# Second FFN product by Strassen's algorithm over chunk pairs, with the sums on VectorE and GpSimd

## What was changed

The 32 chunks are taken in 16 pairs. For a pair the rounded hidden rows are a 2x2 block matrix (two chunks of 128 tokens by two halves of 2048 hidden columns), and the weights are one of 2x2 (two halves of the hidden columns by two halves of 512 outputs). The second FFN product is then formed from seven block products (Winograd's form of Strassen's algorithm) of 16 matmuls of 128x512 each, where it took 128 matmuls for two chunks. All sums are of integers, which the formats hold exactly.

- The four sums of weight blocks are made on GpSimd during the attention, as the weights are rounded, and stored as fp8; seven weight blocks are loaded where there were four quarters of one matrix.
- The four sums of hidden blocks are made on VectorE, in f16, on the transposed tiles.
- Products share PSUM banks; ScalarE copies partial sums from one bank to another three times a pair (`snap`); VectorE takes the results out in six operations of 128x512.
- The residual is added on GpSimd, from a second load of the row; the input row of the FFN and the residual have buffers of their own.
- The variance of the hidden row takes three small operations where it took seven; the rounded hidden values are made plain integers in place, in f16.
- The products of a pair stand 10 to 17 blocks behind the pair's first block of the first product.

```diff
-    F2 = [pt(p2, "F2a", [128, 1024]), pt(p2, "F2b", [128, 1024])]
+    XP = [pt(p2, "XP%d" % i, [128, 512]) for i in range(4)]
...
-    w2r = sb2("w2r", [128, 32 * D], F8)
+    wb = [None] * 7
+    for blk in (0, 1, 5, 4):
+        wb[blk] = sb2("wb%d" % blk, [128, 16 * 512], F8)
...
+    M1, M2, M6, M5, M7, M3, M4 = range(7)
+    W_OF = (0, 1, 5, 4, 6, 2, 3)
+
+    BEHIND = (10, 11, 13, 14, 15, 16, 17)
+    LAST = 144 - 128
+
+    def products(n):
+        return [(p, k) for k in range(7) for p in [(n - BEHIND[k]) // 8]
+                if (n - BEHIND[k]) % 8 == 0 and 0 <= p < NP]
...
+    def operand(p, k):
+        return hT[SLOTS[p][(0, 1, 4, 0, 2, 1, 3)[k]]]
...
+    def pieces(n):
+        out = []
+        for off, some in ((6, ((), (0,))), (7, ((0,), (1, 2))), (8, ((1, 2), (3,))), (9, ((3,), ()))):
+            d = (n - off) // 4
+            if (n - off) % 4 == 0 and 0 <= d < NTT:
+                out += [(d, b) for b in some[d % 2]]
+        return sorted(out)
...
+        def put_sums(i):
+            q.wait_ge(tq_ready, i + 1)
+            q.dma_start(qw2_s[:, 3:7, i, :], tq[i % 2][:].rearrange("p (s n) -> p s n", s=4)
+                        ).then_inc(tq_st[i % 2], 16)
...
+        load_w2(6)
+        load_w2(2)
+        load_w2(3)
+        load_xi(3)
+        for i in range(2):
+            q.wait_ge(x2_st[i], 16 * (NTT // 2))
...
+        def sum_tiles(i):
+            t = tq[i % 2]
+            w0, w1 = wqo[(2 * i) % 4], wqo[(2 * i + 1) % 4]
+            q.wait_ge(fw_q, 34 + 2 * i)
+            if i >= 2:
+                q.wait_ge(tq_st[i % 2], 16 * (i // 2))
+            step(q.tensor_tensor(t[:, 1536:2048], w1[:, 512:1024], w0[:, 512:1024], ALU.subtract,
+                                 saturate=False))
+            L.settle()
+            step(q.tensor_tensor(t[:, 1024:1536], t[:, 1536:2048], w0[:, 0:512], ALU.add,
+                                 saturate=False))
+            L.settle()
+            step(q.tensor_tensor(t[:, 0:512], w1[:, 0:512], t[:, 1024:1536], ALU.subtract,
+                                 saturate=False))
+            L.done(q.tensor_tensor(t[:, 512:1024], w0[:, 512:1024], w0[:, 0:512], ALU.subtract,
+                                 saturate=False),
+                   tq_ready)
+
+        def add_out(c):
+            q.wait_ge(ny_done, c + 1)
+            q.wait_ge(xr_in[c % XR], 16 * (c // XR + 1))
+            q.tensor_tensor(xr[c % XR][:], xr[c % XR][:], fout[c % 2][:], ALU.add
+                            ).then_inc(y_ready, 1)
...
+            if c % 2 == 0 and p >= 1:
+                if c < NTT:
+                    q.wait_ge(add_go, p)
+                add_out(2 * p - 2)
+                add_out(2 * p - 1)
...
-        def ffn2(d, b):
-            if b == 0 and d > 1:
-                e.wait_ge(f2_free, d - 1)
-            if d == 0:
-                e.wait_ge(w2_in[b], 16)
-                e.wait_ge(x2_ready, NTT)
-            e.wait_ge(qht_in[b], 16 * (d + 1))
-            for k8 in range(8):
-                kc = b * 8 + k8
-                for eh in range(2):
-                    i = e.matmul(F2[d % 2][:, eh * 512:(eh + 1) * 512],
-                                 qhfm[:, kc * 128:(kc + 1) * 128],
-                                 w2r[:, kc * D + eh * 512:kc * D + (eh + 1) * 512],
-                                 start=(kc == 0), stop=(kc == 31))
-            i.then_inc(f2_blk, 1)
...
+        def product(p, k):
+            bank = XP[BANKS[p][(0, 1, 0, 2, 0, 3, 1)[k]]]
+            if p == 0:
+                e.wait_ge(w2_in[W_OF[k]], 16)
+            if k == M1:
+                for b in range(2):
+                    e.wait_ge(qht_in[b], 16 * (p + 1))
+                if p:
+                    e.wait_ge(f2_out, 5 * (p - 1) + 2)
+            if k == M2:
+                for b in range(2, 4):
+                    e.wait_ge(qht_in[b], 16 * (p + 1))
+                e.wait_ge(snap_done, 3 * p + 1)
+            if k == M6:
+                e.wait_ge(s_ready, 4 * p + 2)
+            if k == M5:
+                e.wait_ge(s_ready, 4 * p + 3)
+                if p:
+                    e.wait_ge(f2_out, 5 * (p - 1) + 4)
+            if k == M7:
+                e.wait_ge(snap_done, 3 * p + 2)
+            if k == M3:
+                e.wait_ge(s_ready, 4 * p + 4)
+            if k == M4:
+                e.wait_ge(snap_done, 3 * p + 3)
+            for kc in range(16):
+                i = e.matmul(bank[:], operand(p, k)[:, kc * 128:(kc + 1) * 128],
+                             wb[W_OF[k]][:, kc * 512:(kc + 1) * 512],
+                             start=(kc == 0 and k in (M1, M5)), stop=(kc == 15),
+                             skip_group_check=True)
+            i.then_inc(f2_prod, 1)
+
+        for n in range(4 * NTT + LAST):
             if 1 <= n < 4 * NTT:
                 ffn1(n // 4, n % 4)
-            if n >= LAG_F:
-                ffn2((n - LAG_F) // 4, (n - LAG_F) % 4)
+            if n == 9:
+                open_banks()
+            for (p, k) in products(n):
+                product(p, k)
...
+            step(e.tensor_reduce(sm2[:, 0:2], gst[:, s0:s0 + 10].rearrange("p (g x) -> p g x", g=2),
+                                 AX.X, ALU.add))
+            L.settle()
+            step(e.tensor_scalar(sm2[:, 0:2], sm2[:, 0:2], 1.0 / HID, None, ALU.mult))
+            L.settle()
+            L.done(e.scalar_tensor_tensor(sm2[:, 2:3], sm2[:, 0:1], sm2[:, 0:1], sm2[:, 1:2],
+                                          ALU.mult, ALU.subtract, reverse1=True), v2_ready)
...
+        def left_sums_a(p):
+
+            a1, a2, b1, b2, s2 = [hT[i][:] for i in SLOTS[p]]
+            for b in range(2):
+                e.wait_ge(qht_in[4 + b], 16 * (p + 1))
+            L.done(e.tensor_tensor(b1, a1, b1, ALU.subtract), s_ready)
+            for b in range(2, 4):
+                e.wait_ge(qht_in[4 + b], 16 * (p + 1))
+            if p:
+                e.wait_ge(f2_prod, 7 * (p - 1) + 7)
+            L.settle()
+            L.done(e.tensor_tensor(s2, b2, b1, ALU.subtract), s_ready)
+
+        def left_sums_b(p):
+
+            a1, a2, b1, b2, s2 = [hT[i][:] for i in SLOTS[p]]
+            e.wait_ge(f2_prod, 7 * p + 2)
+            L.settle()
+            L.done(e.tensor_tensor(a1, a1, s2, ALU.add), s_ready)
+            L.done(e.tensor_tensor(a2, a2, s2, ALU.subtract), s_ready)
+
+        def c2_of(c):
+            return c2col[:, c % 4:c % 4 + 1]
+
+        def empty_ca1(p):
+            e.wait_ge(f2_prod, 7 * p + 2)
+            if p:
+                e.wait_ge(y_ready, 2 * p - 1)
+            L.done(e.scalar_tensor_tensor(fout[0][:, 0:512], XP[BANKS[p][1]][:], c2_of(2 * p),
+                                          b2x[:, 0:512], ALU.mult, ALU.add), f2_out)
...
+        def empty_m5(p):
+            e.wait_ge(f2_prod, 7 * p + 4)
+            if p:
+                e.wait_ge(y_ready, 2 * p)
+            step(e.scalar_tensor_tensor(fout[0][:, 512:1024], XP[BANKS[p][2]][:], c2_of(2 * p),
+                                        b2x[:, 512:1024], ALU.mult, ALU.add))
+            L.done(e.scalar_tensor_tensor(fout[1][:, 512:1024], XP[BANKS[p][2]][:],
+                                          c2_of(2 * p + 1), b2x[:, 512:1024],
+                                          ALU.mult, ALU.add), f2_out)
+
+        def empty_ca2(p):
+            fo = fout[0][:, 512:1024]
+            e.wait_ge(f2_prod, 7 * p + 6)
+            L.settle()
+            L.done(e.scalar_tensor_tensor(fo, XP[BANKS[p][3]][:], c2_of(2 * p), fo,
+                                          ALU.mult, ALU.add), f2_out)
+
+        def empty_b(p):
+            fo = fout[1][:, 512:1024]
+            e.wait_ge(f2_prod, 7 * p + 7)
+            L.done(e.scalar_tensor_tensor(fo, XP[BANKS[p][0]][:], c2_of(2 * p + 1), fo,
+                                          ALU.mult, ALU.add), f2_out)
+            L.done(e.scalar_tensor_tensor(fout[1][:, 0:512], XP[BANKS[p][1]][:], c2_of(2 * p + 1),
+                                          b2x[:, 0:512], ALU.mult, ALU.add), f2_out)

...
-        def add_out(c):
-            xs = xq[:, (c % XB) * D:(c % XB + 1) * D]
-            e.wait_ge(ny_done, c + 1)
-            L.done(e.tensor_tensor(xs, xs, fout[c % 2][:], ALU.add), y_ready)
...
+            even, p = c % 2 == 0, (c - 2) // 2
+            if c == 2:
+                e.wait_ge(bias_in, 16)
+            if even and p >= 1:
+                norm_out_a(2 * p - 2)
+                empty_b(p - 1)
+                norm_out_m(2 * p - 2)
+                norm_out_a(2 * p - 1)
             if c + 2 < NTT:
                 norm_in_b(c + 2)
                 quant_in(c + 2)
+            if even and p >= 1:
+                norm_out_m(2 * p - 1)
             if c + 3 < NTT:
                 norm_in_a(c + 3)
-            if c == 2:
-                e.wait_ge(bias_in, 16)
-            if 2 <= c < NTT + 2:
-                norm_out_a(c - 2)
-                norm_out_m(c - 2)
+            if not even and 0 <= p < NP:
```

(129 more changed lines are left out.)

184 lines of the change are left out of this document (112 added, 72 removed).

## What the kernel has to compute

```python
x = x + layernorm(attn(layernorm(x)))     # attn: 16 heads, gated linear recurrence, then Wo
x = x + layernorm(ffn(x))                 # D = 1024, HID = 4096

def ffn(x):
    h = layernorm(x, ln1_w, ln1_b)
    h = bitlinear(h, w1, b1)              # x rounded to 8-bit integers per token, w to -1, 0, 1
    h = gelu(h)
    h = layernorm(h, ln2_w, ln2_b)
    return bitlinear(h, w2, b2)

def bitlinear(x, w, b):
    sx = 127 / max|x| (per token);  sw = 1 / mean|w|
    qx = clip(round(x * sx), -128, 127);  qw = clip(round(w * sw), -1, 1)
    return (qx @ qw.T) / (sx * sw) + b
```

## Baseline

| | us |
|---|---|
| three timed runs | 1664.74, 1672.51, 1745.62 |
| median | 1672.51 |
| span of the profiled execution, slowest core | 1661.1 |
| busy: TensorE, VectorE, ScalarE, GpSimd | 1488.8, 1272.0, 1279.0, 231.4 |

### One profiled run, no edit

How to read it: one execution, slowest core, us unless ns; L and a number is a source line. 1 busy time by engine, 2 the same in 40 slices (tenths; PEclk the granted TensorE clock), 3 DMA queues, 4 the chain that set the end, 5 groups by cost and what they waited for, 6 DMA issues and landing times.

```text
span 1661.1 us, 30781 instructions; the slowest of 8 cores (1649.5 to 1661.1 us)
## 1 busy us (share of the span) xinstructions
PE 1488.8 (90%) x9510; PEld 799.3 (48%) x9510; DVE 1272.0 (77%) x2089; ACT 1279.0 (77%) x2066; POOL 231.4 (14%) x283
## 2 busy tenths in 40 slices
PE   2689898989988998467999999999999999999995
PEld 1456565656655665332444444444444444444442
DVE  3578787877888887476778787878787878787754
ACT  3678878888988887448788787878787878787871
POOL 1122222222222222100010101010101010101000
PEclk9889999999999999778999999999999999999998
DMA  8878898888999989864343434343333343434323
GB/s 269 268 241 278 280 306 282 280 281 264 280 306 296 273 270 278 265 238 134 57 90 83 89 83 89 83 89 83 90 83 93 80 87 86 93 80 86 76 64 77
DMA packets 238066, 283.75 MB, mean 171 GB/s; under 512 B 178224, under 2 KB 187072, under 8 KB 232400
## 3 DMA queue, kind: packets, MB, share of 16 engines
q1 hardware_dynamic: 231104, 243.97, 52.5%
q0 software_dynamic: 6800, 37.80, 7.6%
HBM read 197.35 MB, written 42.51 MB: 144 GB/s over the span
## 4 chain that ended last, share of the span: by engine, by line
PE 55%; DVE 15%; ACT 10%; DMA 9%; issue 7%; POOL 1%; DVEq 1%; SPq 1%; ACTq 0%; POOLq 0%
PE F2b L890 13%; PE F1a L806 13%; PE F2a L890 13%; PE F1b L806 12%; ACT s_E L1421 4%; DMA s_E<-lts 2%; DMA qw2s<-s_wqo 2%; DVE s_ksm L965 2%; DMA lts<-s_ltp 1%; DVE s_Ab L1016 1%; ACT s_wst L1376 1%; DVE s_ssq L963 1%; DVE s_wqo L1067 1%; PE KO L765 1%; PE KO L670 1%
## 5 line engine op out<-in xcount | busy, mean ns | idle before, releaser
L890 PE MATMUL F2a<-s_w2r,s_qhfm 128*128 128x512 fp8e4 x1024 | 235.0, 384 | 7.6 <-DMA s_qhfm<-s_uh 7.6
L806 PE MATMUL F1b<-s_w1r,s_qxfm 128*128 128x512 fp8e4 x1024 | 233.9, 382 | 4.7 <-ACT F1b L1459 4.7
L890 PE MATMUL F2b<-s_w2r,s_qhfm 128*128 128x512 fp8e4 x1024 | 232.7, 381 | 4.8 <-DMA s_qhfm<-s_uh 4.8
L806 PE MATMUL F1a<-s_w1r,s_qxfm 128*128 128x512 fp8e4 x1024 | 231.5, 379 | 1.9 <-DMA s_qxfm<-s_xu 1.9
L1421 ACT ACTIVATE s_E<-s_E,s_ebias 128x128 f32<-128x128 f32 x512 | 154.6, 390 | 12.9 <-POOL s_E L575 12.9
L890 PEld LDWEIGHTS F2a<-s_w2r,s_qhfm 128*128 128x128 bf16 x1024 | 100.9, 99 | 132.0 <-issue 13.7
L1598 ACT ACTIVATE s_uh<-s_gel,s_mmagic 128x1024 bf16<-128x1024 f16 x128 | 145.3, 1137 | 22.6 <-DVE s_gel L1147 22.6
L806 PEld LDWEIGHTS F1b<-s_w1r,s_qxfm 128*128 128x128 bf16 x1024 | 100.6, 98 | 127.9 <-issue 8.9
L890 PEld LDWEIGHTS F2b<-s_w2r,s_qhfm 128*128 128x128 bf16 x1024 | 100.7, 98 | 127.0 <-issue 7.6
L806 PEld LDWEIGHTS F1a<-s_w1r,s_qxfm 128*128 128x128 bf16 x1024 | 100.0, 98 | 122.9 <-issue 2.4
L1583 ACT ACTIVATE s_gel<-F1a,s_c1col 128x1024 f16<-128x1024 f32 x64 | 71.3, 1113 | 100.3 <-PE F1a L806 100.1
(11 more groups left out here) (175 smaller groups left out, 2674.8 us busy)
## 6 DMA issues: line engine op xcount, KB each, us to landing
s_E<-lts POOLq DMA_DIRECT2D x32, 1024.0 KB, 11.5
s_wst<-w1T SPq DMA_DIRECT2D x64, 512.0 KB, 9.2
s_wst<-w2T SPq DMA_DIRECT2D x64, 512.0 KB, 8.4
s_xin<-x SPq DMA_DIRECT2D x32, 512.0 KB, 10.1
s_Pb<-pts SPq DMA_DIRECT2D x64, 256.0 KB, 9.9
s_xres<-x SPq DMA_DIRECT2D x32, 512.0 KB, 10.9
x2s<-s_xres SPq DMA_DIRECT2D x32, 512.0 KB, 9.6
s_xq<-x2s SPq DMA_DIRECT2D x32, 512.0 KB, 4.2
```

What stands on the lines that cost most here:

```text
L806: i = e.matmul(out, qxfm[c % 2][:, kc * 128:(kc + 1) * 128], w1r[:, lo:lo + 512], start=False, stop=(kc == 7), skip_group_check=True)
L890: i = e.matmul(F2[d % 2][:, eh * 512:(eh + 1) * 512], qhfm[:, kc * 128:(kc + 1) * 128], w2r[:, kc * D + eh * 512:kc * D + (eh + 1) * 512], ...
```

## Timing with the edit

The edit cost 6.5% of the run time.

The changed kernel takes 1774.7 us (median) where the kernel before takes 1664.8 on the same chip: ratio 1.0653, 95% interval 1.0618 to 1.0688. It is slower by 6.5%. Ratios and intervals here are of fast runs alone: some executions of either kernel are some per cent longer (1745.62 us once before; 1798.37 once after, with a lower granted clock on the cores of one die) and stay out of them.

The account below looks back on a forecast made before the run. VectorE was to become the bound at 54.4 us a pair, gaining some 10 us in all; against this about +9 us at the end and 3 us in attention gave no real change: 1669 us, range 1635 to 1702.

Parts of the forecast that it names:

- TensorE's saving, capped by VectorE: FFN pairs: TensorE falls from 55.1 to 51.6 us, but VectorE binds at 54.4, gaining 0.7 a pair, some 10 in all.
- +9 us at the end: End of kernel: last five products follow the last chunk's sums, and a slower engine adds the residual; about +9 us.
- +3 us in attention: Attention stage: the weight sums on GpSimd may cost 3 us.
- the two engines, VectorE and GpSimd, hindering each other: FFN pairs: GpSimd and VectorE slow each other; a residual addition might cost VectorE up to 2.0 us.
- its pessimistic case: FFN pairs: each loses 2 to 3 us to hindrance and products waiting for sums; 1710 us; slower overall 0.20.
- The step on VectorE's load: FFN pairs: VectorE's work goes from 52 to 54.4 us a pair, so it becomes the bound instead of TensorE.

## Review

### Why the prediction was wrong

The prediction was 1669 us and no real change; measured were 1774.7 us, against 1664.8 before. It summed four terms: TensorE's saving, capped by VectorE at 0.7 us a pair or 10 us in all; +9 us at the end; +3 us in attention; and nothing for the two engines, VectorE and GpSimd, hindering each other. That last term was the step that failed most; losses of about 100 us in all were left out of the sum or set too small. (Its terms come to +2 us, which gives 1667 and not 1669; that decides nothing.)

**Main cause: GpSimd's residual additions stand VectorE still, about 54 us.** The prediction saw that the two engines hinder each other and that an addition might cost VectorE up to 2 us, but put this among its risks and added nothing for it; its pessimistic case, 1710 us, had 2 to 3 us a pair. The trace shows the price was paid in full. Of a pair's two additions, one lengthened the bias addition of an even chunk from 2.29 us to 4.25, and the other fell on a scaling (1.35 us, 3.28 where it was hit) or on the multiplication behind it, whose means over the chunks rose by 0.48 and 0.46 us. That is 2 x 0.94 + 1.96 = 3.8 us of VectorE in a pair, to take 2.45 us of additions off it. With nothing altered but the moment of the two additions, so that they run beside a reduction of 4.42 us, which they do not lengthen, the kernel took 1721.0 us: 54 us less than the changed kernel, and a pair 54.5 us instead of 57.9.

TensorE's granted clock is no second cause of this part. It was 0.97 from 1000 to 1600 us, where it was 1.00 before, but in these 600 us VectorE waited 1.2 us for ScalarE and not at all for TensorE, so VectorE's own program set the length of a pair. With the additions moved, the clock was 1.00 again.

The Trainium skill, "SBUF — State Buffer", section "SBUF: two separate sides", says that the port pair VectorE and GpSimd share is an exclusive lock held for a whole instruction, taken by VectorE in a two-port mode or with two inputs in SBUF. The trace agrees: the f16 scaling and bias addition were stretched by 1.93 and 1.96 us, and the reduction, of one input, stayed at 4420 ns.

**The step on VectorE's load was right.** It said that VectorE's order, and not TensorE, would bind a pair at 54.4 us, as four sums and six exits from PSUM eat most of the saved matmuls. Once the additions were out of the way, a pair took 54.5 us, and VectorE waited for other engines only 14 of 600 us, all for GpSimd's powers, while TensorE stood still for 33. So seven products for eight were worth 844.3 us against 854.0 for this stretch, 10 us, where TensorE alone could have given 53 (3.4 us in each of 15.5 pairs). With three of the four sums cut to a sixty-fourth of their width a pair took 52.9 us.

**Attention, forecast +3 us, lost 27.** Only the sums themselves had been thought of. Sums of weight blocks cut to 32 columns of 512, in 14 of 16 slices, brought back just 8 to 14 us (759.4 us, where four kernels with full sums have 767 to 774). Without sums and stores the last row of attention left VectorE at 739.2 us (740.1 before, 767.4 in the changed kernel). With the stores alone, and no engine waiting for their buffers, it left at 740.7. So the stores by themselves are nearly free in attention; the rest goes with the sums and with what waits around them. GpSimd takes its work in order, has two buffers for sums, and stands still until a store has landed (9.5 to 22.4 us by core, and 28.7 to 44.7 with the narrow sums), with the next mask of attention behind it. Who pays is shown by ScalarE's groups from 500 to 780 us. In the changed kernel:

```profile
L1652 ACT ACTIVATE s_E<-s_E,s_ebias 128x128 f32<-128x128 f32 x160 | 48.2, 387 | 44.9 <-POOL s_E L677 44.9
```

In the kernel before, and with the sums cut to 32 columns:

```profile
L1421 ACT ACTIVATE s_E<-s_E,s_ebias 128x128 f32<-128x128 f32 x165 | 49.8, 389 | 6.6 <-POOL s_E L575 6.6
...
L1653 ACT ACTIVATE s_E<-s_E,s_ebias 128x128 f32<-128x128 f32 x176 | 53.0, 386 | 29.1 <-POOL s_E L677 29.1
```

With the stores alone:

```profile
L1650 ACT ACTIVATE s_E<-s_E,s_ebias 128x128 f32<-128x128 f32 x168 | 50.6, 387 | 6.1 <-POOL s_E L679 6.1
```

ScalarE's wait for the mask is 44.9 us in the changed kernel, 6.6 before, and 29.1 and 6.1 in the two runs (one core each; over the eight cores 39.1 to 44.9, 5.0 to 6.6, 25.9 to 35.0 and 4.9 to 6.2). How the 19 us that the narrow sums left are divided is not shown: their own 25 us on GpSimd, its wait for the stores, its wait of 8 us for VectorE's rounded tile, and VectorE's wait for GpSimd before it may reuse that tile all left together. A run with full sums and more buffers was not made.

**The passage from attention to the FFN was not in the sum; it lost 13 us.** Three additional weight blocks, 1 MB each, and a wait for the last stores stood ahead of the transpose of chunk 1 in the DMA queue. The chain of waits of the changed kernel (what ended last, followed back to what released it):

```profile
by line: DMA x2s<-s_xres 27.3%; PE F1a L944 24.4%; DMA s_qxfm<-s_xu 16.8%; PE KO L903 5.8%; PE F1b L944 5.8%; issue 4.6%; ACT s_junk L1823 2.2%; DVE s_xres L1100 2.2%; ACT F1a L1690 2.0%; ACT s_gel L1816 1.8%; ACT s_xu L1679 1.7%; DVE s_bns
...
796.22 10.10 DMA s_qxfm<-s_xu
```

The store took 16.41 us, and the transpose behind it 10.10. It looked as if the wait was the cause, but moving the wait alone left this stretch at 39.6 us: the transpose was issued 3 us sooner after the last row and took 17.12 us, behind the same loads. With the three loads behind it as well, in the kernel without weight sums and their stores, it took 6.95 us, and the stretch 26.0 us, as before; with the stores back the stretch took 29.3. So some 10 of the 13 us go with the place of the loads. (The loads alone, with the wait in its old place, were not tried.)

**The end, forecast +9 us, lost 14.** The last five products, 20.4 us without a pause, follow two sums; four blocks, 15.7 us in all, followed a transpose before. This was seen. The chain of waits at the end of the kernel before:

```profile
1624.36 4.43 DVE s_sm L1142
...
1635.29 15.67 PE F2b L890 x64
...
1656.84 1.23 DVE s_xq L1168
```

At the end of the changed kernel:

```profile
by line: PE XP L1050 35.2%; issue 6.3%; DVE s_sm L1310 5.7%; PE F1b L944 4.4%; PE F1a L944 4.4%; DMA s_hT<-s_gel 4.0%; POOL s_xr L701 3.0%; DVE s_gel L1300 3.0%; DVE s_gel L1308 3.0%; DVE s_sm L1383 2.9%; DVE s_gel L1316 1.8%; DVE s_gel L12
...
1714.82 4.43 DVE s_sm L1310
...
1730.62 1.22 DVE s_hT L1323
...
1731.94 1.24 DVE s_hT L1329
...
1733.31 20.40 PE XP L1050 x80
...
1758.11 2.22 DVE s_sm L1383
...
1760.41 1.25 ACT s_fout L1806
```

On these cores the end is 16 us longer, and three stretches share it. From the last reduction's end to the last products it takes 14.1 us for 6.5, as an exit from PSUM, a copy between banks and the two sums now stand in that chain. The products add 4.7: 3.45 for the fifth block, and the rest with TensorE's granted clock, which after pauses of 5.9 and 3.4 us was 0.50 (the lower of its two levels) from 1733 to 1736 us, where it was 0.70 as the last blocks began before (1634 to 1638 us). Behind the products it takes 3.7 us more. GpSimd's first addition falls there on a VectorE operation of 128x1, which takes 2.22 us:

```profile
1757.97 2.34 POOL L701 TENSOR_TENSOR s_xr<-s_xr,s_fout 128x1024 f32<-128x1024 f32 x1
```

Then the last row's own addition takes 2.33 us, where VectorE needed 1.23 before. "GPSIMD Engine Reference" in the Trainium skill, section "4.1 Engine selection", puts an operation of two inputs on GpSimd at about twice VectorE's time. The trace agrees: 2.33 to 1.23.

With the additions moved, the weight sums and their stores left out, and the loads later, the kernel took 1671.4 us, 0.3% above the kernel before: the first three causes (additions, attention, passage) make up nearly all of the loss, and what remains is the 14 us lost at the end of the FFN less the 10 us won in it.

### What to carry to other kernels

Saving work on the engine that binds is worth only the distance to the next engine's chain in order: here 0.6 us of 3.5 a pair, and the sums that buy the saving are paid on just that next engine. Moving an operation from VectorE to GpSimd is no gain by itself; look at which VectorE operation will run beside it, and gate it with a count that really holds it there. Where an engine that works in order waits for a store's buffer, look at whose work stands behind it; and let loads for later stand behind the small transfer that is needed first.

### What the runs showed of the hardware that was not expected

- A GpSimd addition of 128x1024 f32 (2.35 us) held up even a VectorE operation of 128x1, which took 2.22 us instead of 0.15 at the kernel's end, but did not lengthen a VectorE reduction of 128x4096 f16 (4420 ns with it and without it).
- GpSimd's fp8 sums of 128x512 took 1.13 us each, half the 2.35 us of its f32 addition of twice the columns: 2.2 and 2.3 ns a column, so the smaller type saved next to nothing.

GpSimd's groups of the changed kernel, 500 to 780 us:

```profile
L686 POOL TENSOR_TENSOR s_tq<-s_wqo 128x512 fp8e4<-128x512 fp8e4 x16 | 18.1, 1134 | 30.6 <-DMA qw2s<-s_tq 22.4 <-DVE s_wqo L1231 8.2
...
L694 POOL TENSOR_TENSOR s_tq<-s_wqo 128x512 fp8e4<-128x512 fp8e4 x16 | 17.5, 1093 | 0.0
```

- A DMA transpose of one 128x1024 row took 6.95 us with none of the 3 MB of loads ahead of it, 10.10 with all of them and a wait of 12 us ahead of it, and 17.12 with the loads directly ahead of it.
